# A fused state-space and feed-forward layer: the last projection in the token layout, and all decays in the two PSUM rooms

### What does this kernel compute?

```python
def step(h, inp):                          # selective scan, 16 states for each of 256 channels
    d, b, c, ut = inp
    dA = jnp.exp(d[:, :, None] * A)        # the decay
    h = dA * h + (d * ut)[:, :, None] * b[:, None, :]
    y = jnp.einsum('bdn,bn->bd', h, c)
    return (h, y)
...
def _tlin(x, w, s):
    return jnp.einsum('bsi,oi->bso', x, w) * s
h = jax.nn.silu(_tlin(x, w1_w, w1_s)) * _tlin(x, w2_w, w2_s)
h = jax.nn.gelu(_tlin(h, h1_w, h1_s), approximate=False)
h = jax.nn.gelu(_tlin(h, h2_w, h2_s), approximate=False)
return _tlin(h, w3_w, w3_s)                # added to the layer's x
```

### What does the change do?

The constant `w3_s` is multiplied once by its output scales, which are laid out along the free axis. `fill_w3` and `take_w3` go: `fill_tok` takes each 128 x 128 piece of `hidB` as the stationary operand against the scaled `w3_s`, four to a sequence, and adds the transpose of `x1T` in the same PSUM place. `AHEAD` becomes empty, so all decays alternate between the two rooms of `bank_d`. The tables of places are replaced throughout; four rows of them are shown.

```diff
-                  ("w1_s", FC), ("w2_s", FC), ("h1_s", FC), ("h2_s", FC), ("w3_s", 1),
+                  ("w1_s", FC), ("w2_s", FC), ("h1_s", FC), ("h2_s", FC),
...
-AHEAD, AHEAD_LEAD = (8, 17), 5
+AHEAD, AHEAD_LEAD = (), 5
...
-        "h2_2": (65.5, 63, 63, 67, 63.5, 70.5, 74.5),
-        "h2_3": (63.5, 66, 67, 63, 63, 68, 63.5),
-        "w3": (71.5, 71.5, 71.5, 71, 70, 77.5, 83.5),
-        "tok": (73, 73, 72.5, 73.5, 71, 88.5, 95.5)}
+        "h2_2": (63.5, 63, 67, 67, 63, 71.5, 83),
+        "h2_3": (64, 66.5, 63, 68, 62, 68, 71.5),
+        "tok": (73.5, 71.5, 73, 71, 70.5, 92, 90)}
...
-MERGE_LAG = 2
+MERGE_LAG, W3_AT = 2, 20.0
...
-BY_VECTOR = ("glu0", "res", "up0", "up1", "up2", "up3", "w3")
+BY_VECTOR = ("glu0", "res", "up0", "up1", "up2", "up3")
...
+        w3_scale = sb("w3_scale", [P, HID])
...
-                                 (h2_s[:, :, :], h2), (w3_s[:, :, :], w3)):
+                                 (h2_s[:, :, :], h2), (w3_s[:, :, :], w3),
+                                 (w3_scale[:, :], w3_row.to_broadcast([P, HID]))):
...
-                    wait_filled(dve, g - 1, "w3")
+                    wait_filled(dve, g - 1, "tok")
...
-            def take_w3(g):
-                w = width(g)
-                x1T = rooms(g)[3]
-                wait_filled(dve, g, "w3")
-                dve.scalar_tensor_tensor(x1T[:, :w], bank(g, "w3"), c("w3_s"), x1T[:, :w],
-                                         ALU.mult, ALU.add).then_inc(taken_of(g, "w3"), 1)
+            def scale_w3():
+                dve.wait_ge(S.back_w_loaded, 7 * 16)
+                dve.tensor_tensor(w3_s[:, :, :], w3_s[:, :, :], w3_scale[:, :].unsqueeze(1).to_broadcast([P, FC, HID]), ALU.mult).then_inc(S.w3_scaled, 1)
...
-            def fill_w3(g):
-                hidB = rooms(g)[5]
+            def fill_tok(g):
+                x1T, hidB = rooms(g)[3], rooms(g)[5]
+                wait_taken(pe, g, "res")
+                wait(pe, S.w3_scaled, 1)
                 wait_hidden(pe, g, "h2_")
-                for q in range(FC):
-                    ins = pe.matmul(bank(g, "w3"), w3_s[:, q], hidB[:, q, :width(g)], start=(q == 0), stop=(q == FC - 1))
-                return ins
-
-            def fill_tok(g):
-                x1T = rooms(g)[3]
-                wait_taken(pe, g, "w3")
                 for s in range(sequences(g)):
-                    ins = pe.transpose(bank(g, "tok")[:, s * P:(s + 1) * P], x1T[:, s * LEN:(s + 1) * LEN], ident[:, :])
+                    at = slice(s * LEN, (s + 1) * LEN)
+                    for q in range(FC):
+                        pe.matmul(bank(g, "tok")[:, at], hidB[:, q, at], w3_s[:, q], start=(s == 0 and q == 0), stop=False, skip_group_check=True)
+                    ins = pe.matmul(bank(g, "tok")[:, at], x1T[:, at], ident[:, :], start=False, stop=True, is_transpose=True, skip_group_check=True)
                 return ins
```

More of the change, by code:

```diff
@@ L47 @@
 POOL_UNITS = (3, 8, 12, 17, 21, 26, 30)
-AHEAD, AHEAD_LEAD = (8, 17), 5
-FILL = {"norm": (-44.5, -25, -30, -27, -27, -26.5, -26),
[12 rows of a table removed]
[L67 to L70, removed]
[22 rows of a table removed]
-        "tok": (73, 73, 72.5, 73.5, 71, 88.5, 95.5)}
-SETUP = {"fuse": -12.5, "wi0": -12.5, "wo0": 4.5, "wi1": -12, "wo1": 9.5, "wi2": 10, "wo2": 11, "wi3": 18.5,
-         "wo3": 18.5, "wi4": 20, "wo4": 19.5, "wi5": 22, "wo5": 24.5, "wi6": 25.5, "wo6": 27, "wi7": 30.5,
-         "wo7": 29}
@@ L97 @@
-MERGE_LAG = 2
-TAKE_LAG = {"norm": (30.5, -1, -46, -50, -56, 0.5, -64.5),
[12 rows of a table removed]
-            "out": (3.5, -68, 0.5, 2, 2, 2, 2),
[18 rows of a table removed]
[L132 to L142, removed]
@@ L143 @@
-DECAY_LEAD = 2
-VEC = {"gated": ((20.5, 20, 20, 21, 21.5, 19, 20.5), (34.5, 36, 36, 36, 36, 37, 38.5)),
[6 rows of a table removed]
[L153 to L160, removed]
+AHEAD, AHEAD_LEAD = (), 5
@@ new lines @@
+FILL = {"norm": (-47.5, -27, -29.5, -26.5, -27.5, -27.5, -29),
[12 rows of a table added]
+        "out": (36, 36, 37, 37, 37, 36, 38),
+        "glu1": (39, 37.5, 39.5, 39, 39, 38, 45),
+        "glu0": (39.5, 42, 40.5, 41, 41.5, 41, 45),
+        "res": (41.5, 42, 41.5, 41, 41.5, 40, 46),
[21 rows of a table added]
+        "tok": (73.5, 71.5, 73, 71, 70.5, 92, 90)}
+SETUP = {"fuse": -29, "wi0": -9.5, "wo0": 4.5, "wi1": -4.5, "wo1": 9, "wi2": 11, "wo2": 13, "wi3": 17.5,
+         "wo3": 17.5, "wi4": 18, "wo4": 19.5, "wi5": 21, "wo5": 21.5, "wi6": 25, "wo6": 30, "wi7": 27,
+         "wo7": 29}
@@ new lines @@
+MERGE_LAG, W3_AT = 2, 20.0
+TAKE_LAG = {"norm": (23, 1, -18.5, -183.5, -49, -37, -58),
[12 rows of a table added]
+            "out": (4.5, -53.5, 0.5, 1.5, 2, 2, -32),
[18 rows of a table added]
+            "tok": (-119.5, -108.5, -67.5, 1.5, -17, -59, -104.5)}
+ACT_AT = {"scale": (-47.5, -46.5, -42, -36, -36, -41.5, -41.5),
+          "normalise": (-40, -28, -32.5, -28.5, -28, -28, -30.5),
+          "softplus": ((-24, -6.5, -5, -6.5, -6.5, -6, -8.5), (10.5, 4, 4.5, 1, 0.5, 5, -2)),
+          "copied": ((18.5, 19, 20, 18.5, 18.5, 16.5, 19.5), (35, 34.5, 34.5, 33.5, 33.5, 33.5, 41)),
+          "front": (-0.5, -12.5, -10.5, -10, -11, -11, -11.5),
+          "silu": (51.5, 52, 53.5, 52.5, 51, 53, 40.5),
+          "skip": ((5.5, 6, 12.5, 15.5, 15.5, 15, 8), (31.5, 15.5, 22.5, 26.5, 17, 27, 22)),
+          "sigmoid": (41, 40.5, 42.5, 41, 42, 42.5, 51),
+          "gelu": ((61.5, 61.5, 62, 61.5, 60, 72.5, 118.5), (73.5, 69.5, 69, 70.5, 70, 104.5, 112.5)),
+          "power": (-42, -30, -35, -30.5, -30, -33, -31)}
@@ new lines @@
+DECAY_LEAD = 2
+VEC = {"gated": ((20, 20, 21, 21, 21.5, 19, 21), (36, 36, 36, 36, 37, 37.5, 43.5)),
[5 rows of a table added]
+       "stats": (-36, -42.5, -38.5, -33, -32.5, -33, -32.5),
+       "aggr": (-31, -42, -36, -32, -32.5, -32.5, -32.5)}
+GPS = {"residual": (-42.5, -12.5, -20, -16.5, -13.5, -18, -5),
+       "delta": ((-26, -5, -4.5, -4.5, -5, -3.5, -6.5), (10.5, 4.5, 6, 6, 3, 9.5, 4.5)),
+       "inputs": ((-33, -5, -4.5, -4.5, -4.5, -3.5, -6), (12, 10.5, 11, 7.5, 7, 12, 6)),
+       "mix": (-46, -39, -42, -35, -34.5, -34.5, -37.5)}
@@ L165 @@
 TURN = (19.0, 36.0)
[L168 to L171, removed]
+LOADS = {"x": (-74, -45, -44, -47, -37.5, -42.5, -45),
+         "bc_store": ((-7, -9, -9, -8.5, -9.5, -9.5, -9.5), (4, 3.5, 6, 4, 7.5, 7.5, 6)),
+         "selected": ((35, 14.5, 24.5, 29, 18.5, 23, 19), (38, 25.5, 33, 32, 19.5, 28, 21.5), (45.5, 31, 34.5, 38, 19.5, 29.5, 70), (69.5, 39, 42.5, 40.5, 25, 40.5, 84)),
+         "store": (74.5, 79.5, 79.5, 77, 77, 59, 54)}
 BACK_AT = 3.0
@@ L227, in build @@
 def build(nc, x, expert_ids, columns, conv_rows, w_in, w_x, w_dt, w_out, w_reduce, w_glu,
-          wi, wo, factors, w1, w2, h1, h2, w3, merged, bc_store, out):
+          wi, wo, factors, w1, w2, h1, h2, w3, w3_row, merged, bc_store, out):
     PI = float(np.pi)
@@ L320, in build @@
             x_loaded0 x_loaded1 scaled_ready cond_done stats_done aggr_done var_log rstd_ready shift_ready xn_ready resid_ready
-            filled taken0 taken1 u_ready z_ready gate_ready h1_ready h2_ready
+            filled taken0 taken1 u_ready z_ready gate_ready h1_ready h2_ready w3_scaled
             abs_ready exp_ready log_ready delta_ready du_ready starts_marked
@@ L1113, in _ @@
                             take_up(g, f)
-                    if rel == slot(VEC, g, "w3"):
-                        take_w3(g)
                 if at == SETUP["fuse"] + MERGE_LAG:
                     take_fused()
+                if at == W3_AT:
+                    scale_w3()
                 for e in range(EXPERTS):
@@ L1181, in fill_glu @@
             def fill_glu(g, m):
-                wait(pe, S.back_w_loaded, 6 * 16)
+                wait(pe, S.back_w_loaded, 7 * 16)
                 gy = rooms(g)[0]
@@ L1281, in fill @@
                     ins = fill_h2(g, int(name[3]))
-                elif name == "w3":
-                    ins = fill_w3(g)
                 else:
@@ L1376 @@
         host(ffn + "w1_s").reshape(FC, P).T, host(ffn + "w2_s").reshape(FC, P).T, host(ffn + "h1_s").reshape(FC, P).T,
-        host(ffn + "h2_s").reshape(FC, P).T, host(ffn + "w3_s").reshape(P, 1),
+        host(ffn + "h2_s").reshape(FC, P).T,
         np.repeat(host("condB_deltat").reshape(BATCH // 2, 2).T, P // 2, axis=0),
@@ L1393 @@
         "h2": chunked(host(ffn + "h2_w").T), "w3": chunked(host(ffn + "w3_w").T),
+        "w3_row": host(ffn + "w3_s").reshape(1, HID),
     }
```

### Where does the old version spend its time?

The page is one execution under the profiler, slowest core; times in us unless marked ns, Lnnn a source line. Parts: engine busy times, 40 slices in busy tenths (PEclk is TensorE's granted clock), DMA queues, the critical chain, the costliest instruction groups (busy, mean ns, idle before and its releaser), DMA issues.

```text
span 1005.1 us, 13837 instructions
## 1 busy us (share of the span) xinstructions
PE 913.3 (91%) x4368; PEld 596.3 (59%) x4368; DVE 901.2 (90%) x696; ACT 794.8 (79%) x1294; POOL 849.9 (85%) x427
## 2 busy tenths in 40 slices
PE   4798777879989999999989999999989998999998
PEld 3555455756755566555755666556756585557556
DVE  2898999999999999999999999999999999998700
ACT  6968866898789976998599977898689968888632
POOL 0697998899999998999989898999999999778300
PEclk9798889889999999999999999999999999999999
DMA  3866765546636755556545836566465666545100
GB/s 111 280 207 210 208 183 148 160 151 211 207 121 190 211 160 176 174 172 190 174 139 171 252 118 197 162 194 177 159 198 151 205 178 180 171 151 137 63 1 16
DMA packets 97671, 167.44 MB, mean 167 GB/s; under 512 B 9920, under 2 KB 33408, under 8 KB 97344
## 3 DMA queue, kind: packets, MB, share of 16 engines
q1 hardware_dynamic: 97600, 166.57, 55.0%
HBM read 159.19 MB, written 7.34 MB: 166 GB/s over the span
## 4 chain that ended last, share of the span: by engine, by line
PE 30%; DVE 29%; issue 19%; ACT 12%; POOL 8%; DMA 2%; DVEq 0%; POOLq 0%; ACTq 0%; SPq 0%
DVE bank_d L1025 21%; PE bank_y L1322 7%; PE bank_m L1151 5%; POOL state L637 4%; ACT L668 4%; DVE state L1023 4%; PE bank_m L1235 3%; PE bank_m L1228 3%; DVE state L1030 3%; ACT bank_d L796 3%; POOL state L642 2%; PE bank_m L1242 2%; DMA c_rows<-bc_store 1%; PE bank_m L1201 1%; PE bank_m L1217 1%
## 5 line engine op out<-in xcount | busy, mean ns | idle before, releaser
L637 POOL TENSOR_TENSOR state<-du,b_rows 128x1024 f32<-128x1024 f32 (+1 forms) x288 | 616.6, 2166 | 46.9 <-PE bank_y L1322 43.7
L1025 DVE TENSOR_TENSOR_SCAN bank_d<-bank_d,state 128x1024 f32<-128x1024 f32 (+1 forms) x225 | 460.9, 2048 | 15.3 <-ACT bank_d L796 14.5
L796 ACT ACTIVATE bank_d<-delta,a_neg 128x512 f32<-128x512 f32 (+1 forms) x540 | 323.1, 634 | 79.0 <-DVE state L1030 73.6
L1322 PEld LDWEIGHTS bank_y<-ident,state 128*128 128x128 f32 x2048 | 240.9, 145 | 80.9 <-issue 62.4
L1322 PE MATMUL bank_y<-ident,state 128*128 128x128 f32 x2048 | 264.3, 280 | 17.1 <-DVE gated L1041 12.2
L1030 DVE TENSOR_TENSOR state<-bank_d,c_rows 128x1024 f32<-128x1024 f32 (+1 forms) x225 | 248.2, 1103 | 6.4
L642 POOL TENSOR_TENSOR state<-state,c_rows 128x1024 f32<-128x1024 f32 (+1 forms) x63 | 133.5, 2119 | 12.2 <-DVE state L1023 11.4
L1151 PE MATMUL bank_m<-xnT,w_conv 128*128 128x508 f32 (+7 forms) x288 | 117.8, 556 | 2.1 <-DVE x1T L1050 1.0
L1235 PE MATMUL bank_m<-hidA,h_s 128*128 128x512 f32 (+1 forms) x256 | 110.7, 581 | 6.6 <-ACT hidA L868 6.4
L1228 PE MATMUL bank_m<-hidB,h_s 128*128 128x512 f32 (+1 forms) x256 | 107.4, 567 | 1.9 <-DVE hidB L1064 1.0
L1023 DVE TENSOR_TENSOR_SCAN state<-bank_d,state 128x1024 f32<-128x1024 f32 (+1 forms) x45 | 91.9, 2041 | 0.0
(11 more groups left out here) (149 smaller groups left out, 1020.1 us busy)
## 6 DMA issues: line engine op xcount, KB each, us to landing
b_rows<-bc_store SPq DMA_DIRECT2D x256, 256.0 KB, 5.0
c_rows<-bc_store SPq DMA_DIRECT2D x256, 256.0 KB, 4.7
wsel<-merged SPq DMA_DIRECT2D x32, 512.0 KB, 3.4
merged<-hidA SPq DMA_DIRECT2D x8, 512.0 KB, 3.1
h_s<-in_h SPq DMA_DIRECT2D x2, 1024.0 KB, 9.6
xin<-in_x SPq DMA_DIRECT2D x7, 256.0 KB, 4.1
out<-cT SPq DMA_DIRECT2D x7, 256.0 KB, 3.8
wsel<-in_factors SPq DMA_DIRECT2D x8, 160.0 KB, 3.4
```

Source lines behind the costliest of these rows:

```text
L637: nc.gpsimd.tensor_tensor(split(unit_state(u)), du[:, d, :, :width(g)], per_half(b_rows, u), ALU.mult).then_inc(S.bx_ready, 1)
L796: ins = act.activation(split(unit_decay(u))[:, h], delta[:, d, h, :width(g)], ACT.Exp, scale=a_neg[:, h, n:n + 1])
L1025: dve.tensor_tensor_scan(decay, decay, drive, 0.0, ALU.mult, ALU.add).then_inc(S.scanned, 1)
L1322: ins = pe.matmul(bank_y[:, h, s * P:(s + 1) * P], split(unit_state(u))[:, h, s * LEN:(s + 1) * LEN], ident[:, :], start=(n == 0 and s == ...
```

### How fast was the old version?

| | |
|---|---|
| time, median of 3 runs | 1011.33 us (1011.26 to 1012.2) |
| the profiled execution's own time, its span | 1006.92 us, 1005.1 us |
| TensorE busy | 913.3 us, 91% |
| VectorE busy | 901.2 us, 90% |
| GpSimd busy | 849.9 us, 85% |
| ScalarE busy | 794.8 us, 79% |
| chain that ended last | PE 30%, DVE 29%, issue 19%, ACT 12%, POOL 8% |

### What was expected?

VectorE was taken as the full engine mid-kernel, with TensorE close behind and setting the tail. Of 12.4 us of savings, 11.8 of them net off VectorE, 8 were counted as arriving: 1003.5 us, range 996 to 1011.

### What happened to the run time?

Slower: a run takes 0.63% more time than it did.

After the change the kernel takes 1017.27 us, median of 7 runs (1014.89 to 1017.53); the kernel before, beside it, 1011.26 us (1005.35 to 1012.2). The ratio is 1.0063, with a 95% interval of 1.0039 to 1.0087: slower by 0.6%, outside the range that was forecast (996 to 1011 us).

A forecast was written before the change was run, and what follows sets the result against it.

The forecast's parts named there:

- The work off VectorE: Shorter early scans and no w3 evictions, less one new scaling of w3_s: net 11.8 us off VectorE.
- the 6.4 forecast: The 18 early scans moved from SBUF to PSUM: 5.6 us saved on 14 full-width, perhaps 0.8 on 4 half-width.
- ScalarE has less lead over two units in 32: Cost of no third room, judged against VectorE's present waits for ScalarE of only 7.7 us over 175 full scans.
- the sum: The forecast's total: 8 of the 12.4 us counted as arriving, giving 1003.5 us.
- TensorE, forecast to gain under 2 us of work: Sixteen 128-column products, 3.67 us against 3.45 for four of 512: 0.2 us per full group, under 2 us in all.
- The end of the kernel, forecast 0.6 us shorter: VectorE's 0.49 us between w3 and tok at the very end goes, about 0.6 us with its handovers.
- the rest of the gain: TensorE, 96% busy, cannot follow VectorE the whole way; its rest lands in the tail, which TensorE sets.
- The way to the other side: Table loads and evictions meet two-room decays; VectorE waits 1 us more at 18 units and some around: 1015 us.
- Its other half: In the 1015 us case, the re-timed tables defer work to a tail bound by TensorE.
- A slower kernel: Outcome of the whole kernel being slower by over 0.2%, chance 0.15.

### Why was the prediction wrong?

Each group of sequences passes through 32 units, counted from 0, with one scan each on VectorE. ScalarE makes a decay, a factor of the scan, for each unit, in a buffer that is called a room here: two in PSUM, and before the change a third in SBUF for units 8 and 17. GpSimd makes the scan's input, and VectorE, for seven units GpSimd, weighs (multiplies) the result.

The main cause: by taking the decays of units 8 and 17 out of their own SBUF room, the change took away the one decay that carried VectorE over ScalarE's table switch near unit 8 of each group. There ScalarE loads a table (1.28 us), does a gelu (1.92 us) and another (0.67 us), and loads the first table again (1.28 us), 5.1 us without a decay; with two rooms VectorE then stands for 0.7 to 2.5 us in each of groups 2 to 7. Its waits for decays went from 14.5 to 29.3 us, and 11.1 us of the latter lie ahead of units 7 to 10 of groups 2 to 7, where there had been 0.5. With both gelus there replaced by a relu, so that the two loads go, the kernel after falls by 8.6 us to 1008.7 us and those waits to nothing, while the kernel before, edited in the same way, stays at 1011.4 us. With the third room alone taken out of the kernel before, the waits at those units rise from 0.5 to 20.6 us.

Point by point:

- The work off VectorE, forecast as 11.8 us (shorter scans, no evictions of w3, one scaling more): right in kind and nearly in size. Busy time fell by 10.3 us, 901.2 to 890.9, of which 8.8 us between the first scan and the last. The scans that GpSimd weighs went from 135.2 to 128.7 us (79.7 + 12.1 + 37.5 + 5.9 before, 111.7 + 17.0 after), 6.5 us against the 6.4 forecast. The saving of 0.4 us a scan was taken as the price of reading SBUF; it came from scans that were slowed beside GpSimd's work, since three of the 14 took 2.28 us from SBUF as well.
- "ScalarE has less lead over two units in 32, though VectorE waits for it only 7.7 us over 175 full scans now": this is the step that failed. The 7.7 us was the wait with the third room in use, ahead of the full-width scans that VectorE weighs itself (14.5 us ahead of all scans), and it was taken as a measure of what that room is worth. All waits for decays grew by 14.8 us, where the sum left 4.4 us for everything that might be given back. The question to ask was what ScalarE does just before each scan from the third room; the trace before showed 6.4 us without a decay there, at 682.71 to 689.07.
- The arithmetic that results: from the first scan's start to the last one's, VectorE's idle time went from 29.6 to 48.3 us, 18.6 more, against 8.8 us less work (885.5 to 876.7). The first scan starts 0.7 us later. Together the last scan starts 10.6 us later. Of the 18.6 us, 14.8 are waits for decays, 10.6 of them ahead of units 7 to 10 of groups 2 to 7; the other 3.8 are spread over small changes in other waits.
- TensorE, forecast to gain under 2 us of work: right, 913.3 to 914.1 us busy. The end of the kernel, forecast 0.6 us shorter: right, 59.1 to 58.6 us from the last scan's start. TensorE was also named as the engine that would hold the rest of the gain back, at the end of the kernel; what held it back were mostly VectorE's waits for ScalarE's decays.
- The way to the other side that the prediction gave, ScalarE's table loads meeting only two rooms, 1015 us, is the way that came, at 1017.27 us. Its other half, work pushed into a longer end of the kernel, did not come, and the waits gather near unit 8 and not at both units alike. A slower kernel was given 0.15, and the range ended at 1011.
- The new places were treated as neutral in the sum. They are not: the kernel before with only its third room taken away takes 1062.65 us, and with only the projection in the token layout 1018.91 us; the kernel after with its third room put back takes 1042.25 us. Each part is worth what its places make of it.

Without the table switch the change is worth 1008.7 against 1011.4 us, a gain of 2.7 us, still less than the 10.3 us off VectorE. There VectorE's idle time is still 12.1 us more than in the kernel before, edited alike (40.9 against 28.8 us from the first scan to the last), and it is spread: waits for decays are 16.6 us against 13.6, waits for GpSimd's scan inputs 3.6 against 0.5, and one for a load of `c_rows` 2.5 against none. No run takes these apart.

### What carries over to other kernels?

A small wait in a profile is measured with every buffer in place; before a buffer is dropped, find what its producer does in the time just ahead of each use, and lay that absence against the time that the buffers left can cover. Here 5.1 us of absence met two rooms, of which one was in use, and it cost 0.7 to 2.5 us in each of six groups. And where a kernel's order has been tuned to one set of buffers, taking a part away or putting it back alone measures the order as much as the part: a control that removes the suspected event from both kernels tells more than an undo.

### What did the runs show of the hardware?

- The scan from SBUF is not slower because SBUF is slow. The quickest of them before the change took 2.28 us, the same as in PSUM; the mean of 2.68 us came from the others, of 2.40 to 4.09 us, each of which began while a GpSimd instruction ran, where the three of 2.28 us began with GpSimd idle. With other places they took up to 6.88, 7.39 and 8.38 us, and the first of these, with the third room put back into the kernel after, ended about one scan's length after GpSimd had ended a row of four products at 740.35. The Trainium skill's page "SBUF — State Buffer", section "Who interferes with whom", says that a VectorE instruction with two SBUF inputs contends with a GpSimd instruction that reads SBUF. The traces agree, with 6.88 us against 2.28. The same section of the Trainium skill says that the order of issue decides who is blocked. By the records of the scan of 7.39 us, which began at 274.24, two GpSimd products that began after it, at 274.83, ran to 279.49, and it ended 2.14 us behind them: there the measurement differs, as the one that came first waited.
- It goes both ways: with no scan reading two SBUF operands, GpSimd's full-width `delta` sums went from a mean of 2.93 us to 2.37, its `resid` sums from 1.56 to 1.29, and its busy time from 849.9 to 827.0 us. With the third room alone taken out of the kernel before they came to 2.36, 1.28 and 827.5 us, so it is the room and not the new places. The kernel's time did not fall with it in either place.
- A table load took 1.28 us in all 68 cases before and all 70 after, and where the function behind it had its input ready it began 0.02 us later (690.59 + 1.28, then 691.89).
